# A vision transformer's embedding stage: the large products move from GpSimd to ScalarE and VectorE, one tile later

### What is the reference?

```python
EPS = 1e-15
def _expmap0(v, c):
    norm = jnp.linalg.norm(v, axis=-1, keepdims=True)
    sn = jnp.sqrt(c) * jnp.maximum(norm, EPS)
    return jnp.tanh(sn) * v / sn

def _mobius_add(x, y, c):
    x2 = jnp.sum(x * x, axis=-1, keepdims=True)
    y2 = jnp.sum(y * y, axis=-1, keepdims=True)
    xy = jnp.sum(x * y, axis=-1, keepdims=True)
    num = (1.0 + 2.0 * c * xy + c * y2) * x + (1.0 - c * x2) * y
    den = 1.0 + 2.0 * c * xy + c ** 2 * x2 * y2
    return num / jnp.maximum(den, EPS)
...
# x: (64, 3, 224, 224) f32, z: (768, 192), pos_enc: (196, 192)
patches = _unfold_patches(x, p)                  # 64 x 196 x 768
v = jnp.einsum('bnf,fd->bnd', patches, z)
h = _expmap0(v, CURV)
pos = _expmap0(pos_enc, CURV)
out = _mobius_add(h, pos[None, :, :], CURV)
...
h = h + attention(_layernorm(h)); h = h + experts(_layernorm(h))
```

### What does the change do?

The join of alpha, v, beta and pos leaves GpSimd: ScalarE makes beta * pos column by column and VectorE adds alpha * v to it, both within columns 10 to 13 of the next tile. The last product, sums and tanh of a tile also run in the first columns of the next tile. The small weights come in whole rows into a part of vbuf, VectorE spreads them, and their turns take place between the columns of the first tile. pos is loaded first. Five of the eight clearing steps of xdisp follow after the last image load; the other three are issued in the layer stage, and the clearing of the sum buffer follows a step later. The clearing of the sink rows of `out` is gone.

```diff
+FILL_PARTS, FILL_CHUNKS, FILL_STEPS, FILL_FIRST = 128, 96, 8, 5
+FILL_EACH = FILL_CHUNKS // FILL_STEPS
...
+    JOIN = {10: range(0, 3), 11: range(3, 7), 12: range(7, 11), 13: range(11, GRID)}
...
-            load(0, 0)
-            sp.dma_start(zw[:], z.rearrange("(k p) d -> p k d", p=128)).then_inc(z_loaded, 16)
             sp.dma_start(pos[:].rearrange("p w d -> p (w d)"),
...
-            sp.wait_ge(spread_set, 3)
-            for k in range(6):
-                sp.dma_start(n_qkv[:, k].rearrange("p c h d -> p (c h) d")[:, :, 0:HEAD_DIM],
-                             w_qkv[k * HALF:(k + 1) * HALF].rearrange("p (h d) -> p h d", d=HEAD_DIM)
-                             ).then_inc(w_loaded, 16)
...
+            load(0, 0)
+            sp.dma_start(zw[:], z.rearrange("(k p) d -> p k d", p=128)).then_inc(z_loaded, 16)
+            sp.dma_start(r_qkv, w_qkv.rearrange("(k p) d -> p k d", p=HALF)).then_inc(w_loaded, 16)
...
-            for k in range(TILES // 2 - 1):
-                for par in range(2):
-                    sp.wait_ge(rows_sb, UNIT * (2 * k + par + 1))
-                    load(2 * k + 2 + par, par)
-                    fill(2 * k + par + 1)
-            fill(FILL_STEPS - 1)
+            for tile in range(2, TILES):
+
+                sp.wait_ge(rows_sb, UNIT * (tile - 1))
+                load(tile, tile % 2)
+            for step in range(FILL_FIRST):
+                sp.dma_start(slots[:, step * FILL_EACH:(step + 1) * FILL_EACH],
+                             empty[:].unsqueeze(1).broadcast_to([FILL_PARTS, FILL_EACH, FILL_COLS])).then_inc(filled, 16)
             sp.wait_ge(w_kept, 16 * W_KEPT)
...
-                need(pool, h_stored, 16 * tl)
-                wide = [TROWS, GRID, DIM]
-                nc.gpsimd.tensor_tensor(vbuf[:, par], vbuf[:, par], alpha[:].unsqueeze(2).broadcast_to(wide), ALU.mult)
-                link(nc.gpsimd.tensor_tensor(hbuf[:], pos[:], beta[:].unsqueeze(2).broadcast_to(wide), ALU.mult))
-                nc.gpsimd.tensor_tensor(hbuf[:], hbuf[:], vbuf[:, par], ALU.add).then_inc(h_sb, 1)
+                nc.gpsimd.tensor_tensor(beta[:], beta[:], den[:], ALU.mult).then_inc(ab_ready, 1)
                 pool.wait_ge(h_sb, tl + 1)
...
 TensorE, def tile:
+                    elif not first:
+                        bank = 4 + ((1 - par) * (UNIT // 2) + (GRID - 1) // 2) % 2
+                        product(UNIT * tl - 1, GRID - 1, 0)
+                    if first:
+                        turn_weight(w)
...
 ScalarE:
+            def tanh(tl):
+                act.wait_ge(tanh_in, tl + 2)
+                nc.scalar.activation(th[:], norm[:], ACT.Tanh).then_inc(tanh_out, 1)
+
+            def weigh_pos(tl, cols):
+
+                if cols[0] == 0:
+                    act.wait_ge(ab_ready, tl + 1)
+                    need(act, h_stored, 16 * tl)
+                for w in cols:
+                    nc.scalar.activation(hbuf[:, w], pos[:, w], ACT.Copy, scale=beta[:, w:w + 1]).then_inc(pb_sb, 1)
...
-                pair(tl, par, GRID // 2 - 1)
-                act.wait_ge(tanh_in, tl + 2)
-                nc.scalar.activation(th[:], norm[:], ACT.Tanh).then_inc(tanh_out, 1)
+                    if tl:
+                        if w == 1:
+                            pair(tl - 1, 1 - par, GRID // 2 - 1)
+                        if w == 6:
+                            tanh(tl - 1)
+                        if w in JOIN:
+                            weigh_pos(tl - 1, JOIN[w])
...
 VectorE:
+            def join(tl, par, cols):
+
+                for w in cols:
+                    dve.wait_ge(pb_sb, UNIT * tl + w + 1)
+                    last = nc.vector.scalar_tensor_tensor(hbuf[:, w], vbuf[:, par, w], alpha[:, w:w + 1], hbuf[:, w],
+                                                          ALU.mult, ALU.add)
+                if cols[-1] == GRID - 1:
+                    last.then_inc(h_sb, 1)
...
+                    if first:
+                        copy_weight(w)
...
+                    else:
+                        if w == 0:
+                            sum_up(tl - 1, 1 - par, GRID // 2 - 2)
+                        if w == 2:
+                            dots(tl - 1, 1 - par, GRID // 2 - 1)
+                        if w == 3:
+                            sum_up(tl - 1, 1 - par, GRID // 2 - 1)
...
+                    if not first and w in JOIN:
+                        join(tl - 1, 1 - par, JOIN[w])
...
+            dve.wait_ge(w_loaded, 16 * W_LOADS)
+            nc.vector.tensor_copy(n_qkv[:].rearrange("p k c h d -> p (k c h) d")[:, :, 0:HEAD_DIM],
+                                  r_qkv.rearrange("p k (h d) -> p (k h) d", d=HEAD_DIM))
...
+            tile(0, 0, first=True)
...
 layer stage, sync queue:
+            done, parts = FILL_FIRST * FILL_EACH, FILL_CHUNKS - FILL_FIRST * FILL_EACH
+            sp.dma_start(xdisp.rearrange("(p n) c -> p (n c)", p=FILL_PARTS).rearrange(
+                "p (k f) -> p k f", k=FILL_CHUNKS)[:, done:], zeros[:, 0:FILL_COLS].unsqueeze(1).broadcast_to(
+                    [FILL_PARTS, parts, FILL_COLS])).then_inc(cleared, 16)
...
+                if isinstance(s, int) and s == 1:
+                    clear_sum()
...
 layer stage, GpSimd, dispatch:
+                if isinstance(f, int) and f == 0:
+                    pool.wait_ge(cleared, 16)
```

More of the change, by code:

```diff
@@ L29 @@
 NTOK = IMAGES * TOKENS
-FILL_PARTS, FILL_CHUNKS, FILL_STEPS = 128, 96, 8
+FILL_PARTS, FILL_CHUNKS, FILL_STEPS, FILL_FIRST = 128, 96, 8, 5
+FILL_EACH = FILL_CHUNKS // FILL_STEPS
 FILL_COLS = SLOTS * XCOLS // FILL_PARTS // FILL_CHUNKS
@@ L113, in embed @@
     empty = sb("empty", [FILL_PARTS, FILL_COLS])
+    r_qkv = vbuf[0:HALF, 1, 0:6]
+    r_g = vbuf[0:HALF, 1, 6:9].rearrange("p k d -> p (k d)").rearrange("p (g k d) -> p g k d", g=2, k=3)
+    r_p = vbuf[0:HALF, 1, 9:11]
     n_qkv = sb("n_qkv", [HALF, 6, 2, 4, HEAD_PAD])
@@ L128, in embed @@
     w_loaded = sem("w_loaded")
+    w_spread = sem("w_spread")
     z_loaded = sem("z_loaded")
@@ L145, in embed @@
     tanh_out = sem("tanh_out")
+    ab_ready = sem("ab_ready")
+    pb_sb = sem("pb_sb")
     h_sb = sem("h_sb")
@@ L175, in embed @@
     turn.append(([n_gate[:, 0:FIRST], n_gate[:, FIRST:DIM]], [t["wgate1"][:], t["wgate2"][0:REST]], 1.0, EXPERTS))
-    W_LOADS, W_KEPT = 15, 3
+    W_LOADS, W_KEPT = 5, 3
+    JOIN = {10: range(0, 3), 11: range(3, 7), 12: range(7, 11), 13: range(11, GRID)}
     with nc.Block() as block:
@@ L192, in _ @@
                              [GRID, TILE_IMAGES, GRID * DIM])).then_inc(pos_loaded, 16)
-            sp.wait_ge(spread_set, 3)
-            for k in range(6):
-                sp.dma_start(n_qkv[:, k].rearrange("p c h d -> p (c h) d")[:, :, 0:HEAD_DIM],
-                             w_qkv[k * HALF:(k + 1) * HALF].rearrange("p (h d) -> p h d", d=HEAD_DIM)
-                             ).then_inc(w_loaded, 16)
-            for g, w in enumerate((w_g0, w_g1)):
[L199 to L206, removed]
+            load(0, 0)
+            sp.dma_start(zw[:], z.rearrange("(k p) d -> p k d", p=128)).then_inc(z_loaded, 16)
+            sp.dma_start(r_qkv, w_qkv.rearrange("(k p) d -> p k d", p=HALF)).then_inc(w_loaded, 16)
+            for g, w in enumerate((w_g0, w_g1)):
+                sp.dma_start(r_g[:, g], w.rearrange("(k p) d -> p k d", p=HALF)).then_inc(w_loaded, 16)
+            sp.dma_start(r_p, w_proj.rearrange("(k p) d -> p k d", p=HALF)).then_inc(w_loaded, 16)
             sp.dma_start(n_gate[:], Wg).then_inc(w_loaded, 16)
@@ L219, in _ @@
             slots = xdisp.rearrange("(p n) c -> p (n c)", p=FILL_PARTS).rearrange("p (k f) -> p k f", k=FILL_CHUNKS)
[L220 to L228, removed]
-            for k in range(TILES // 2 - 1):
-                for par in range(2):
-                    sp.wait_ge(rows_sb, UNIT * (2 * k + par + 1))
-                    load(2 * k + 2 + par, par)
-                    fill(2 * k + par + 1)
-            fill(FILL_STEPS - 1)
+            for tile in range(2, TILES):
[4 more added lines that the diff above has]
+                             empty[:].unsqueeze(1).broadcast_to([FILL_PARTS, FILL_EACH, FILL_COLS])).then_inc(filled, 16)
             sp.wait_ge(w_kept, 16 * W_KEPT)
-            sp.wait_ge(filled, 16 * (FILL_STEPS + 1))
+            sp.wait_ge(filled, 16 * FILL_FIRST)
         @block.gpsimd
@@ L303, in tile @@
                 link(nc.gpsimd.tensor_scalar(beta[:], x2[:], -1.0, 1.0, ALU.mult, ALU.add))
-                link(nc.gpsimd.tensor_tensor(beta[:], beta[:], den[:], ALU.mult))
-                need(pool, h_stored, 16 * tl)
-                wide = [TROWS, GRID, DIM]
-                nc.gpsimd.tensor_tensor(vbuf[:, par], vbuf[:, par], alpha[:].unsqueeze(2).broadcast_to(wide), ALU.mult)
-                link(nc.gpsimd.tensor_tensor(hbuf[:], pos[:], beta[:].unsqueeze(2).broadcast_to(wide), ALU.mult))
-                nc.gpsimd.tensor_tensor(hbuf[:], hbuf[:], vbuf[:, par], ALU.add).then_inc(h_sb, 1)
```

(94 more changed lines are left out.)

### What does the profiler show before the change?

One profiled execution on the slowest core, in us unless ns is written; L12 is line 12 of the kernel. 1 busy time (PEld: TensorE's weight loads), 2 busy tenths in 40 slices (PEclk: granted clock), 3 DMA queues, 4 the chain that ended last, 5 costly groups with the idle time before them and its releaser, 6 DMA issues. The chain is left out here.

```text
span 4417.5 us, 86996 instructions
## 1 busy us (share of the span) xinstructions
PE 3824.5 (87%) x28984; PEld 3435.9 (78%) x28984; DVE 2953.4 (67%) x8125; ACT 1945.2 (44%) x5925; POOL 1571.7 (36%) x1432
## 2 busy tenths in 40 slices
PE   3777489999999999999999999999957777777873
PEld 2777378888888888888888888888857777777773
DVE  2655367787787777777778778778745555555552
ACT  1333244454454454444444445445434444444441
POOL 1444513333433433333333333333333333333332
PEclk9888799999999999999999999999979999999997
DMA  7778021000000000000000000000056666666766
GB/s 170 181 182 215 23 100 39 21 14 14 12 12 11 11 12 10 11 12 9 9 11 9 10 9 9 10 8 8 6 125 151 159 159 155 155 151 156 164 164 145
DMA packets 233925, 312.85 MB, mean 71 GB/s; under 512 B 76998, under 2 KB 175595, under 8 KB 229138
## 3 DMA queue, kind: packets, MB, share of 16 engines
q1 hardware_dynamic: 159474, 272.65, 24.0%
q0 software_dynamic: 74384, 39.33, 5.1%
HBM read 231.22 MB, written 186.39 MB: 95 GB/s over the span
## 5 line engine op out<-in xcount | busy, mean ns | idle before, releaser
L703 POOL DMA_INDIRECT xdisp<-xrow,slot x768 | 798.1, 1039 | 1224.8 <-DVE slot L1113 994.9
L923 ACT ACTIVATE probT<-PS 99x396 f32<-99x396 f32 x640 | 320.1, 500 | 715.7 <-PE PS L781 715.7
L951 ACT ACTIVATE prob<-PS,nmax 99x197 f32<-99x197 f32 x1280 | 530.7, 423 | 221.9 <-DVE nmax L1140 220.1
L1354 PE MATMUL PS<-e_wd,e_inter 116*96 116x192 f32 x2048 | 385.5, 345 | 187.7 <-DMA e_wd<-in_L_ffn_W_down 187.0
L1354 PEld LDWEIGHTS PS<-e_wd,e_inter 116*96 116x96 f32 x2048 | 338.4, 171 | 216.0 <-DMA e_wd<-in_L_ffn_W_down 210.6
L1140 DVE TENSOR_REDUCE nmax<-PS 99x2 f32<-99x394 f32 x640 | 358.7, 561 | 197.1 <-PE PS L771 188.4
L1418 DVE SCALAR_TENSOR_TENSOR e_w1l<-e_w,e_w1h 128x464 f16<-128x464 f32 x256 | 164.6, 643 | 462.9 <-ACT e_w2hl L1375 461.2
L771 PE MATMUL PS<-kT,qT 128*99 128x198 f32 x2048 | 447.9, 341 | 0.9 <-ACT prob L951 0.9
L731 PE MATMUL PS<-probT,vn 99*32 99x198 f32 x2048 | 439.8, 337 | 3.7 <-ACT probT L923 3.7
L823 PE MATMUL PS<-k_wsd,inter 116*99 116x192 f32 x2048 | 379.6, 329 | 0.6 <-DVE inter L1033 0.6
L771 PEld LDWEIGHTS PS<-kT,qT 128*99 128x99 f32 x2048 | 313.2, 165 | 84.2 <-ACT prob L951 41.8
(11 more groups left out here) (218 smaller groups left out, 9882.1 us busy)
## 6 DMA issues: line engine op xcount, KB each, us to landing
e_w<-in_L_ffn_W_gate_up SPq DMA_DIRECT2D x128, 464.0 KB, 5.3
e_wd<-in_L_ffn_W_down SPq DMA_DIRECT2D x128, 348.0 KB
ximg<-in_x SPq DMA_DIRECT2D x24, 1568.0 KB
xdisp<-empty SPq DMA_DIRECT2D x8, 3852.0 KB, 39.6
e_xb<-xdisp SPq DMA_DIRECT2D x128, 240.8 KB, 14.2
e_w<-in_L_ffn_W_gate_up SPq DMA_DIRECT2D x128, 232.0 KB, 8.7
xdisp<-xrow,slot POOLq DMA_INDIRECT x768
out<-zeros SPq DMA_DIRECT2D x1, 9456.0 KB, 26.8
```

The costliest lines, as they stand in the source:

```text
L703: nc.gpsimd.indirect_dma_start(xdisp[:, :], bass.IndirectOffsetOnAxis(slot[0:rows, p, tile, k:k + 1], 0), xrow[0:rows, p, tile, :], None, ...
L923: return nc.scalar.activation(dst, src, ACT.Copy)
L951: ins = nc.scalar.activation(prob[:, n % 2, tile, 0:TOKENS], tiles(n % 2, ROWS, PADDED, TOKENS)[:, tile, :], ACT.Exp, bias=nmax[:, n % 2, ...
L1354: ins = mm(PS[0:HALF, BY, tile * DIM:(tile + 1) * DIM], inter[:, b % 2, j, s], wd[:, b % DEEP, j, :], start=(j == 0), stop=(j == ECHUNKS - 1))
```

### How long did it take before?

| | us |
|---|---|
| median of 3 launches | 4401.63 |
| profiled execution, its own time | 4419.15 |
| its span | 4417.5 |
| busy in the span: PE / DVE / ACT / POOL | 3824.5 / 2953.4 / 1945.2 / 1571.7 |
| issuing the six loads of n_qkv on the sync queue, from 5.28 us | 33.78 |
| mean of the 112x384 copy PSUM to vbuf (L398, ACT) | 0.491 |
| mean of the product prods of vbuf and pos, 112x384 (L464, DVE) | 1.717 |
| the same product at 268.48 us, GpSimd idle | 0.55 |
| POOL L308, L309, L310, mean of one | 4.769, 4.948, 6.032 |
| DMA share and rate, 260 to 320 us | 0.73, 185 GB/s |

### What was expected?

TensorE's matmuls were taken to bound the embedding wherever nothing else stops them; 113 (tiles) + 38 (start) + 9 - 10 (end) = 150 us off 4401.6 gave 4252 us, between 4225 and 4300.

### Did it help?

Run time went down by 3.7%.

The changed kernel takes 4247.6 us (median of 4 runs, 4243.29 to 4255.93), the kernel before 4411.32 us in the same comparison (4396.07 to 4425.33): a ratio of 0.9632, 95% interval 0.9591 to 0.9673, or 163.7 us less. The profiled execution took 4255.93 us, its span is 4254.3 us.

What follows compares the result with a forecast made beforehand.

Steps and rivals of the forecast that it cites:

- the tiles: Embedding, 7 tiles after the first: each falls from 54.6 to 38.5 us, 7 x 16 = 113 us saved.
- the start: Before the embedding's first right-hand copy: it comes near 45 us instead of 83.35, 38 us saved.
- the two terms of the end: End of the embedding: pipelined pairs save 9 us; clearing steps delaying the last store take about 10 us back.
- one claim about the layer stage: Layer stage: the clearing moved there lies under idle queues; the sum has no term for it.
- The first tile: Embedding's first tile, which takes in the weight turns: stays near 50 us and gives nothing.
- The rival: Embedding: ScalarE's alpha and beta waits stall tiles to 54.6 us, late clearing holds its end; about 4430 us, slower 0.02.

### Why the prediction came out near the time, and which of its steps missed

The forecast was 4252 us and a gain of 150; measured were 4247.6 us and 163.7. Its mechanism was right for the tiles and half right for the start; the sizes of some terms were off, and the two terms of the end and one claim about the layer stage missed. That the end's two misses nearly cancel is luck.

**The main cause.** The tile fell from 54.6 to 35.9 us, 18.7 us less; over the seven tiles behind the first this is 125.5 of the 166.5 us by which the embedding got shorter. The cause is that two standstills of TensorE went away together: the break between tiles, in which ScalarE's tanh for the finished tile stood ahead of the next tile's rows, and GpSimd's three large products, beside which VectorE's two-operand products don't end (5.03 us for 0.55) and the copy that TensorE needs comes late. The runs price them: with GpSimd's products put back alone the kernel took 4279.21 us (tile 40.9), with the break put back alone 4312.67 us (tile 44.4), with both 4373.24 us (tile 54.7, the old pace) beside 4399.08 of the kernel before. So the break was the larger part, the products the smaller, and about 5 us per tile arose only from both together: TensorE then stands 13.6 us per tile, 3 more than the two parts add up to, and its matmuls take 41.0 us at a mean granted clock of 0.87, 2.3 more than they add up to (0.2 and 35.6 us at 1.00 in the changed kernel).

**The tiles: right cause, size off.** The forecast took 16 us per tile, 113 us in all, where 125.5 came, since it allowed 3 us per tile for GpSimd's small operations beside a busy VectorE. That allowance was not needed. Those operations did slow down (the square of s took 0.58 us at 244.08 us, 0.21 when VectorE was still), but alpha and beta were ready at 251.2 us, before ScalarE came to them at 253.55, so nothing waited. TensorE then sets the pace: 14 columns of 2.53 us are 35.4 us, and the tile took 35.86. The estimate of 0.3 us for each scaled copy and join was too low as well, 0.44 and 0.41 us by the trace (14 in a row take 4.94 and 4.70 us), and cost nothing, as both engines are busy for only 67% of the stretch.

**The first tile: right difference, wrong length.** The forecast said that it "stays near 50 us and gives nothing". From its first right-hand copy to the second tile's it took 39.5 us before and 41.3 after, so it took back 1.9 us. The weight turns inside cost more than that: with the turns and the passes over pos put ahead of it, it took 36.4 us.

**The start: right size, cause half right.** The forecast was 38 us for the first right-hand copy, 41.2 came (42.13 us for 83.35). It named the issuing of cut-up weights (33.8 us) beside the passes over pos. With only the turns and the passes put ahead of the first tile again, whole-row loads kept, the first copy came at 78.63 us and the kernel took 4278.43 us: 36.5 us are the order on the engines, and all that is left for the loads is 4.7 us. The 33.8 us of issuing were not what the start gained: with whole rows the weights were there at 40.8 us, with the cut-up ones at 47.0, only 6.2 us later. What cut-up loads would cost in the new order was not run.

**The end: two terms missed, and nearly cancelled.** The forecast was 9 us less for the pipelined pairs and 10 us more for the clearing steps delaying the last store. Measured were 1.7 us and no delay: GpSimd waits 8.22 us behind the last store, 8.24 before, and with the five clearing steps back between the loads the end is as long (336.12 to 385.49 us, 49.4, for 49.3). The two are one finding. VectorE's last join stands in its queue behind two splits of the shared weights, which wait 21.03 us for ScalarE, so the store goes out late, when the clearing is over. With the join moved ahead of them the store went out 12.2 us earlier, met queues that were still busy (GpSimd waited 12.84 us behind it), and the stage ended 7.6 us earlier; the kernel's time, 4248.36 us beside 4399.08 before (ratio 0.9660, 0.9636 to 0.9683), does not show it.

**The rival did not come true.** It held that ScalarE's waits for alpha and beta would stall each tile back to 54.6 us and late clearing would hold the stage's end, for about 4430 us. That price does not follow from its parts: tiles at the old pace with the start's 38 us saved come to about 4364 us, so the late end alone would have had to cost some 66 us. ScalarE waited for beta only behind the last tile (9.38 us), where nothing is left to overlap.

**The clearing.** The forecast let it lie under idle queues in the layer stage. There the load of the stage's third image is issued over 28.08 us, behind a clearing of 11,556 KB, and VectorE and then TensorE wait; the rows are these, of the changed kernel:

```profile
385.36 0.41 SPq L726 DMA_DIRECT2D xdisp<-zeros  x1
...
389.58 28.08 SPq L712 DMA_DIRECT2D hin<-hseq  x1
...
423.06 0.66 DVE L1081 TENSOR_SCALAR xn<-hin,mv,rstd 99x192 f32<-99x192 f32 x2
...
433.70 0.62 DVE L1063 BATCH_NORM_STATS2 stats<-hin 99x6 f32<-99x192 f32 x2 [3.15 <-DMA hin<-hseq]
...
438.18 0.92 PE L951 MATMUL PS<-k_ident,xrow 99*128 99x99 f32 x4 [3.95 <-DVE xrow L1224]
...
467.93 0.67 DVE L1081 TENSOR_SCALAR xn<-hin,mv,rstd 99x192 f32<-99x192 f32 x2
```

From 423.06 to 467.93 us is 44.9 us, where the same step took 627.07 - 589.25 = 37.8 before. VectorE's wait of 3.15 us for that load stands in its queue ahead of the rows that TensorE needs, so TensorE stands 3.95 us (0.71 at the same place before), and its granted clock is 0.62 from 440 to 450 us, where it was 1.00 from 606 to 616 us before. So these queues were not idle (DMA share 1.04 from 386 to 424 us), and the step cost about 7 us. That is more than the 3.3 us that the span gives back after the embedding; the difference stays open, and the order of the two transfers was not changed in a run. In the embedding, splitting the clearing off brought nothing either: with the five steps back between the loads the tile was again 35.86 us and the kernel took 4255.3 us (ratio 0.9657, 0.9637 to 0.9678).

### What carries over to other kernels?

Where an engine's queue holds the end of one tile ahead of the beginning of the next, move that end some columns into the next tile, and work out by the timeline in which column its inputs are ready. Look at what a slow engine's large instructions do to the other engines before you count them as hidden: two costs that meet in the same stretch don't add up (5.0 and 8.6 us per tile put back singly, 18.8 together), so price them in both orders. And look behind the last tile separately, since an order that is free inside the loop can hold up the stage's end.

### What did the runs show of the hardware?

Beside GpSimd's product over 112 x 2688 elements VectorE's two-operand product took 5.03 us for 0.55, while its one-operand sum (0.94) and its copy from PSUM (0.51) kept their length. Not every GpSimd instruction does this for its whole length: in the changed kernel GpSimd's power over 14 columns ran for 2.61 us, and two VectorE products of two operands that began in it took 0.59 and 0.54 us:

```profile
234.96 2.61 POOL L278 TENSOR_TENSOR norm<-sums,halfp 112x14 f32<-112x14 f32 x1 [6.40 <-DVE sums L492]
234.99 0.59 DVE L487 TENSOR_TENSOR prods<-vbuf 112x384 f32<-112x384 f32 x1
...
235.51 0.54 DVE L488 TENSOR_TENSOR prods<-vbuf,pos 112x384 f32<-112x384 f32 x1
```

"SBUF — State Buffer" in the Trainium skill has the lock held for a whole instruction (section "SBUF: two separate sides"); for the large products these rows agree, for this small one they don't, and the measurement decides. TensorE's idle stretches cost more than their length: with the break alone put back, after 6.19 us of standing still the granted clock was 0.50 from 268.3 to 271.0 us, the lower of its two levels (1.2 GHz), and 12 matmuls took 3.36 us instead of 2.12; from 273 us on, after TensorE had worked without a pause, it was 1.00 again (2.4 GHz). The mean granted clock was 0.88 from 184 to 500 us of the kernel with breaks and products, and 1.00 from 130 to 330 us of the changed one.
